# Second attention's first batch begun inside the last batch of the linear attention

**Trace summary.** How to read it: one execution, slowest core, us unless ns; L and a number is a source line. 1 busy time by engine, 2 the same in 40 slices (tenths; PEclk the granted TensorE clock), 3 DMA queues, 4 the chain that set the end, 5 groups by cost and what they waited for, 6 DMA issues and landing times. The chain is left out here.

```text
span 2124.9 us, 39009 instructions
## 1 busy us (share of the span) xinstructions
PE 1848.9 (87%) x12520; PEld 1017.7 (48%) x12520; DVE 1515.6 (71%) x3845; ACT 924.2 (43%) x1694; POOL 685.9 (32%) x852
## 2 busy tenths in 40 slices
PE   4899999999949995999999993799999999679990
PEld 2543333333238884466666672223333332268880
DVE  2678988888446664788888762878889888346665
ACT  1046666666812221444444441066666666512220
POOL 2221333331336663222222111222333331246660
PEclk9679999999969997899999996699999999889995
DMA  8436343331012224011110005436333330023227
GB/s 192 78 53 134 62 76 68 64 62 30 23 63 72 72 72 156 21 41 41 41 41 31 12 12 108 87 66 142 67 62 68 65 61 19 29 90 122 81 69 247
DMA packets 146420, 154.13 MB, mean 73 GB/s; under 512 B 18828, under 2 KB 134540, under 8 KB 145868
## 3 DMA queue, kind: packets, MB, share of 16 engines
q1 hardware_dynamic: 122406, 107.60, 22.8%
q0 software_dynamic: 12928, 34.49, 4.9%
q10 hardware_dynamic: 10886, 9.55, 2.0%
HBM read 86.75 MB, written 58.34 MB: 68 GB/s over the span
## 5 line engine op out<-in xcount | busy, mean ns | idle before, releaser
L615 DVE TENSOR_REDUCE f_M<-bank 128x1 f32<-128x512 f32 x1024 | 672.4, 685 | 186.9 <-PE bank L898 176.8
L525 ACT ACTIVATE f_PT<-bank 128x512 f32<-128x512 f32 x1024 | 565.9, 607 | 264.2 <-PE bank L917 259.5
L898 PE MATMUL bank<-f_KS,f_QS 96*128 96x512 bf16 x1024 | 410.2, 406 | 56.7 <-DVE f_M L615 27.1
L917 PE MATMUL bank<-f_QS,f_KS 99*128 99x512 bf16 x1024 | 382.9, 387 | 28.1 <-ACT f_PT L525 16.8
L917 PEld LDWEIGHTS bank<-f_QS,f_KS 99*128 99x128 bf16 x1024 | 100.0, 100 | 390.4 <-ACT f_PT L525 277.3
L927 PE MATMUL bank<-f_PT,f_V 128*32 128x512 f32 x2048 | 273.0, 603 | 0.0
L898 PEld LDWEIGHTS bank<-f_KS,f_QS 96*128 96x128 bf16 x1024 | 102.0, 100 | 178.6 <-DVE f_M L615 112.5
L1359 POOL TENSOR_TENSOR la_V<-la_VP,gate 128x512 f32<-128x512 f32 x32 | 41.2, 1287 | 309.7 <-ACT la_VP L1393 309.7
L1164 PE MATMUL bank<-f_room,f2m_gT 128*128 x568 | 137.8, 386 | 0.2
L1164 PE MATMUL bank<-f_room,f1m_gT 128*128 x568 | 137.7, 386 | 0.1
L454 POOL DMA_INDIRECT routed_rows<-f_AO,f_rows_i x128 | 123.5, 965 | 42.1 <-issue 42.1
(11 more groups left out here) (255 smaller groups left out, 3062.0 us busy)
## 6 DMA issues: line engine op xcount, KB each, us to landing
f_QS<-q_parts SPq DMA_DIRECT2D x192, 64.0 KB
f_KS<-k_parts SPq DMA_DIRECT2D x168, 64.0 KB
xr<-f_xr SPq DMA_DIRECT2D x16, 512.0 KB, 3.2
f_room<-in_L_ffn_w SPq DMA_DIRECT2D x2, 4096.0 KB, 21.2
fc_rows<-expert_rows SPq DMA_DIRECT2D x16, 512.0 KB, 10.9
la_rows<-expert_rows POOLq DMA_DIRECT2D x14, 512.0 KB, 5.2
q_parts<-f_q SPq DMA_DIRECT2D x16, 384.0 KB, 2.5
k_parts<-f_k SPq DMA_DIRECT2D x16, 384.0 KB, 2.5
```

Source lines behind the costliest of these rows:

```text
L525: act.activation(PT[:, i % 8, :], score_bank(e, i)[:, :], ACT.Exp).then_inc(probs_ready, 1)
L615: dve.tensor_reduce(M[:, t, h:h + 1], SCM[(a * SC + i) % 3][:, :], AX.X, ALU.max).then_inc(scm_drained, 1)
L898: pe.matmul(SCM[(a * SC + i) % 3][:, :], QS[par][0:K_MAX, h, t * P:(t + 1) * P], KS[par][0:K_MAX, h, :], start=True, stop=True).then_inc(s ...
L917: pe.matmul(score_bank(a, i)[:, :], KS[par][0:K_EXP, h, t * P:(t + 1) * P], QS[par][0:K_EXP, h, :], start=True, stop=True).then_inc(sce_fi ...
```

**Starting point.**

| what | value |
|---|---|
| time, median of 3 runs | 2122.82 us (2121.97 to 2124.51) |
| profiled execution: its time | 2126.62 us |
| profiled execution: its span | 2124.9 us, 39009 instructions |
| busy: PE, DVE, ACT, POOL | 1848.9, 1515.6, 924.2, 685.9 us |
| mean granted TensorE clock | 0.928 |
| 1280 to 1290 us: PE busy, granted clock | 3.00 us, 0.90 |
| 1290 to 1300 us: PE busy, granted clock | 1.57 us, 0.50 |
| 1300 to 1310 us: PE busy, granted clock | 8.10 us, 0.74 |
| 1310 to 1330 us: PE busy | 0.00 us |
| 1330 to 1340 us: PE busy, granted clock | 7.17 us, 0.50 |

**Task.**

```python
x = x + 0.5 * ffn(layernorm(x), ...)      # "f1"
x = x + attn(layernorm(x), ...)           # "la"
x = x + 0.5 * ffn(layernorm(x), ...)      # "f2"

def ffn(hs, ...):                         # 16 heads, 8 values of each head, 8 experts, 2 of them chosen
    Q, K, V = hs @ q_w + q_b, hs @ k_w + k_b, hs @ v_w + v_b
    ao = softmax(Q[..., :8] @ K.T / sqrt(8)) @ V
    mla_out = pad(ao) @ o_w + o_b
    combine = top_2(softmax(mla_out @ router_w + router_b))
    return hs + 0.3 * sum_e combine[e] * (gelu(mla_out @ w1[e] + b1[e]) @ w2[e] + b2[e])

def attn(x, ...):                         # 8 heads of 64, segments of 64 tokens, a memory carried along
    q, k, v = x @ Wq, x @ Wk, x @ Wv      # per segment:
    att_mem = (elu(q) + 1) @ mem / ((elu(q) + 1) @ z)
    att = gate * att_mem + (1 - gate) * softmax(q @ k.T / 8) @ v
    return concat(att) @ Wo
```

**Patch.** The front of f2's first batch is moved into `attention_pass`. Its input is loaded once the linear attention's batch 4 has been stored; its statistics and norm stand in the slots 2 and 3 of the last batch but one; its transposes and its projections of Q, K and V stand in slot 0 of the last batch; VectorE splits Q there and GpSimd splits K. GpSimd also writes the constant rows of the stacks by memset (before: by DMA) and zeroes the V tile. The stacks and V lie in three tiles of memory that `attention_pass` uses before as `qk0`, `sqk0` and `rows`. `attend_and_route` of f2 then starts with its second turn. In both attentions the memsets of V and of `zero_rows` go from VectorE to GpSimd.

```diff
@@ attend_and_route
         def run_turns(eng, turn, after_first=None, after_second=None, after_third=None):
-            turn(None, None, START, None)
+            if not begun:
+                turn(None, None, START, None)
...
-            load(START)
+            load(START + 1 if begun else START)
...
+            for v in fresh:                       # GpSimd; fresh is V[1:] if begun, else both
+                pool.memset(v[:, :, :, :], 0.0).then_inc(v_zeroed, 1)
+            pool.memset(zero_rows[:, :, :], 0.0).then_inc(init, 1)
...
             act.wait_ge(init, INIT)
-            fill_constant_rows(act, START % 2)
+            if not begun:
+                fill_constant_rows(act, START % 2)
...
-            dve.memset(zero_rows[:, :, 0:LAT], 0.0)
...
-            for i in range(2):
-                last = dve.memset(V[i][:, :, :, :], 0.0)
...
@@ attention_pass, SyncE
-            for b in range(B):
+            for b in range(B - 1):
...
+                if b == XB:
+                    sp.dma_start(NX[:, :, :], x_out[0]...).then_inc(n_x_loaded, 16)
+            sp.wait_ge(n_xr_ready, NEXT + 1)
+            sp.dma_start(xr[0]..., NXR[:, :, :]).then_inc(n_xr_stored, 16)
+            sp.wait_ge(n_q3_ready, NEXT + 1)
+            sp.dma_start(q_scr.rearrange("c r t -> r c t"), q3).then_inc(n_split_stored, 16)
+            sp.wait_ge(n_k3_ready, NEXT + 1)
+            sp.dma_start(k_scr.rearrange("c r t -> r c t"), k3).then_inc(n_split_stored, 16)
+            sp.wait_ge(n_constant_rows, 3 * 16 * 2)
+            sp.wait_ge(n_split_stored, NEXT * 32 + 32)
+            for half_of in range(2):              # 24 DMAs of 64 KB
+                for n, (i, j) in enumerate(TERMS):
+                    for to, source in ((QS, q_scr[i]), (KS, k_scr[j])):
+                        sp.dma_start(...).then_inc(n_half_loaded[half_of], 16)
+            sp.wait_ge(n_xr_stored, NEXT * 16 + 16)
+            sp.wait_ge(last_stored, 16)
@@ attention_pass, GpSimd, behind its slots
+            pool.wait_ge(rows_read, B)
+            pool.memset(shared[2][:, :], 0.0).then_inc(n_zeroed, 1)       # 128 x 2048 f32
...
+            pool.wait_ge(am_filled, TILES - T)
+            for i in range(2):
+                pool.memset(shared[i][0:K_MAX, :], 0.0).then_inc(n_constant_rows, 16)   # 96 x 4096 f32
+            pool.memset(KS[K_MAX:K_MAX + PARTS, :, :], 1.0).then_inc(n_constant_rows, 16)   # 3 x 8192 bf16
+            pool.wait_ge(n_constant_rows, 3 * 16 * 2)
...
+            pool.tensor_tensor(NXR, NHS, half, ALU.mult); pool.tensor_tensor(NXR, NXR, NX, ALU.add)
+            pool.wait_ge(filled["mem"], B * U)
+            pool.wait_ge(n_k_ready, NEXT + 1)     # and four operations on 128 x 512 that split K
@@ attention_pass, TensorE
                 make(b, t, "A")
+                if (b, t) == (B - 1, 0):
+                    turn_next()                   # 8 transposes 128 x 128
                 if g is not None:
                     recall(g)
                 make(b, t, "B")
                 if before is not None:
                     project_out(before)
+                if (b, t) == (B - 1, 0):
+                    project_next()                # Q, K: 2 matmuls each, 128 x 512
                 make(b, t, "C")
                 if g is not None:
                     turn_probabilities(g)
                 make(b, t, "D")
+                if (b, t) == (B - 1, 0):
+                    project_next_v()              # 8 matmuls 128 x 128
@@ attention_pass, ScalarE and VectorE
+                if (b, t) == (B - 1, 0):          # ScalarE: two copies of hsT, then Q and K out of PSUM
...
+            act.wait_ge(y_ready, TILES)           # ScalarE issues the last batch's store
+            act.dma_start(x_out[B - 1]..., X[(B - 1) % XB][:, :, :]).then_inc(last_stored, 16)
...
+                if b == B - 2:
+                    prepare_next(t)               # VectorE: statistics at t == 2, norm at t == 3
+                if (b, t) == (B - 1, 0):
+                    split_next_q()
+                if (b, t) == (B - 1, 1):
+                    evacuate_next_v()
```

More of the change, by code:

```diff
@@ L168, in attend_and_route @@
         q3, k3 = sb("q3", [P, PARTS, S], BF16), sb("k3", [P, PARTS, S], BF16)
-        QS = [sb(f"QS{i}", [K_EXP, H, S], BF16) for i in range(2)]
-        KS = [sb(f"KS{i}", [K_EXP, H, S], BF16) for i in range(2)]
-        V = [sb(f"V{i}", [P, T, H, PV_W]) for i in range(2)]
+        begun = given is not None
+        QS = [given["QS"] if begun else sb("QS0", [K_EXP, H, S], BF16), sb("QS1", [K_EXP, H, S], BF16)]
+        KS = [given["KS"] if begun else sb("KS0", [K_EXP, H, S], BF16), sb("KS1", [K_EXP, H, S], BF16)]
+        V = [given["V"] if begun else sb("V0", [P, T, H, PV_W]), sb("V1", [P, T, H, PV_W])]
         M = sb("M", [P, T, H])
@@ L221, in attend_and_route @@
         small_filled, small_ready, folded = sem("small_filled"), sem("small_ready"), sem("folded")
-        init = sem("init")
-        N_INIT = 3
+        init, v_zeroed = sem("init"), sem("v_zeroed")
+        N_INIT = 4
         INIT = N_INIT * (nth + 1)
+        fresh = V[1:] if begun else V
+        V_BEFORE = 6 * nth
+        V_ZEROED = V_BEFORE + 3 * len(fresh)
         constant_rows = [sem("constant_rows0"), sem("constant_rows1")]
@@ L415, in _ @@
             pool.wait_ge(init, INIT)
+            pool.wait_ge(v_zeroed, V_BEFORE + len(fresh))
+            for v in fresh:
+                for two in range(2):
+                    at = two * PV_S + KPH
+                    pool.memset(v[:, :, :, :].rearrange("p t (g two) c -> p t g two c", two=2)[:, :, :, two, at:at + 1],
+                                1.0).then_inc(v_zeroed, 1)
             if nth == 0:
@@ L539, in begin_folds @@
             def begin_folds():
+                if begun:
+                    return
                 if fold is not None:
@@ L575, in evacuate_v @@
             def evacuate_v(a, par, n):
+                if begun and a == START:
+                    return
                 if n == 0:
+                    if a < START + 2:
+                        dve.wait_ge(v_zeroed, V_ZEROED)
                     wait(dve, pv_used, (a - 1) * SC)
@@ L761, in turn @@
                         steps.end()
-            dve.memset(zero_rows[:, :, 0:LAT], 0.0)
[L764 to L767, removed]
-            for i in range(2):
-                last = dve.memset(V[i][:, :, :, :], 0.0)
[L770 to L778, removed]
+            pads = Steps(dve, dve_pads, nth, 1)
             def split_first_q():
+                if begun:
+                    return
                 s = StepsFrom(dve, dve_first, nth * 3, 3)
@@ L788, in split_first_q, with mark_rows @@
                 dve.tensor_tensor(q3[:, 2, :], qres[:, :], q3[:, 1, :], ALU.subtract).then_inc(q3_ready, 1)
+            def mark_rows():
+                dve.wait_ge(init, INIT)
+                dve.memset(zero_rows[:, :, LAT:LAT + 1], -1.0)
+                dve.tensor_tensor(zero_rows[:, :, LAT + 1], w["rung"][:, 0:E],
+                                  w["spare_row"][:, 0:1].to_broadcast([P, E]), ALU.add)
+                dve.memset(chosen[:, T, :], 0.0)
+                pads.own(dve.tensor_copy(start_row[:, :], w["region"][:, :]))
             def await_biases():
@@ L793, in await_biases @@
                     dve.wait_ge(folded, 2)
-            run_turns(dve, turn, after_first=split_first_q, after_third=await_biases)
+            run_turns(dve, turn, after_first=split_first_q, after_second=mark_rows, after_third=await_biases)
             dve.tensor_copy(pad_i[:, :], start_row[:, :]).then_inc(pads_ready, 1)
-            s.end()
+            pads.end()
             make_tables(dve)
@@ L1267, in sem @@
             return new_sem(f"{tag}_{name}")
-        R = sb("rows", [P, T, 2, D])
+        R = shared[2][:, :].rearrange("p (t n d) -> p t n d", n=2, d=D)
         X = [sb(f"x{i}", [P, T, D]) for i in range(XB)]
@@ L1276, in attention_pass @@
         hsT = sb("hsT", [P, DC, S])
-        qk = [sb(f"qk{i}", [P, QK, S]) for i in range(2)]
-        sqk = [sb(f"sqk{i}", [P, QK, S]) for i in range(2)]
+        qk = [shared[0][:, :].rearrange("p (n s) -> p n s", s=S), sb("qk1", [P, QK, S])]
+        sqk = [shared[1][:, :].rearrange("p (n s) -> p n s", s=S), sb("sqk1", [P, QK, S])]
         low = sb("low", [P, 2, S])
@@ L1291, in attention_pass @@
         attT = sb("attT", [P, KC, P])
+        half, zero = sb("half", [P, T]), sb("zero", [P, 1])
         x_loaded, y_ready, y_stored = [sem(f"x_loaded{i}") for i in range(XB)], sem("y_ready"), sem("y_stored")
@@ L1305, in attention_pass, with ffn_sem @@
         init = sem("init")
-        INIT = 7
+        INIT = 9
+        NEXT, PARTS, LATENT = B, 3, ffn["q_w"].shape[2]
+        FH = LATENT // kph
+        TERMS = [(0, 0), (1, 0), (2, 0), (0, 1), (1, 1), (0, 2)]
+        K_TERMS, K_MAX = len(TERMS) * kph, 96
+        q_scr, k_scr, _ = scratch
```

(126 more changed lines are left out.)

19 lines of the change are left out of this document (14 added, 5 removed).

**Effect.** New time over old: 0.9928, so faster.

The kernel after took 2108.82 us (median, 2106.24 to 2109.83), against 2122.64 us before: a ratio of 0.9928, 95% interval 0.9915 to 0.9942. That is 13.8 us gained, half of the 27.7 us that were forecast, and the time lies above the forecast range. The profiled execution took 2108.78 us, with a span of 2107.0 us.

A forecast was written before the change was run, and what follows sets the result against it. The prediction took the boundary's serial chain of 46.1 us as the bound: -46.1 + 3.4 + 7 + 1 + 2.5 + 3 + 1.5 = -27.7, so 2095.0 us, range 2084.0 to 2106.0.

The forecast's parts named there:

- That the front leaves the boundary: Between linear attention's last output and second attention's first score: all 46.1 us leave the path except last store and block switch, 3.4 us.
- The 3 us in it for the collision: At the end of the linear attention: the stack loads' DMAs collide with the last store, allowed 3 us.
- TensorE's own added work: Slot 0 of the linear attention's last batch: projections of Q, K, V and transposes lengthen busy TensorE by 7 us.
- The norm and V's evacuation on VectorE: Norm in the batch before the last, and V's evacuation, on VectorE: may add 1 us.
- GpSimd's list: Idle GpSimd in the last batch: memsets about 17 us, residual and split about 9, from about 1253 to near 1279 us.
- The rival in which GpSimd runs at half speed: GpSimd's list at half speed against VectorE, or late: stacks near 1330 again, plus 7 us TensorE, 2130 us; slower chance 0.03.
- The stacks should be in time, narrowly: Before the second attention: store and 24 loads take 15 us, ending near 1296, when linear attention, store and switch are just done.
- The wait for the second batch's input: Start of the second attention's block: VectorE stands for input issued only at the block's start, 2 to 3 us.
- A loss of 1 to 2 us in the first attention: First attention: ScalarE's constant rows wait for longer GpSimd memsets, 1 to 2 us lost.

**Why the gain was half of the forecast.**

The main cause of the measured outcome: the change put new work of GpSimd beside new work of VectorE. The four norm instructions of the moved front, 1.38 us on VectorE before, stood behind GpSimd's memsets and took 10.41 us, and the last batch of the linear attention grew by 19.3 us where 8 were forecast. Behind this stall lay a second limit of nearly the same length: the next block waits for the store of the last output, and this store lands late while the 24 loads of the stacks are in flight.

- That the front leaves the boundary: right. The 46.1 us between last output and first score became 7.0; 6.4 were forecast for the last store, its collision with the loads, and the switch of blocks. The 3 us in it for the collision were right by luck (the store took 6.3 us, and 3.0 with the loads out of its way): the stall had pushed the store to where the loads were nearly done. With the memsets moved behind the splits of Q and K it took 16.6 us.
- TensorE's own added work, estimated at 7 us: right in size. With the memsets moved behind the splits, the linear attention is 6.5 us longer than before (38.9 us against 32.4 from the last batch's first scores to the last output), VectorE's new work included.
- The norm and V's evacuation on VectorE, "may add 1 us": this step failed. The norm's four tensor_scalar took 10.41 us in place of 1.38, for each stood until a GpSimd instruction beside it had ended, the memsets of 3.58 us above all. TensorE idled 7.78 us for it. Its granted clock, 1.00 (2.4 GHz) until 1255 us, fell while it idled, and was 0.50 (1.2 GHz) from 1260 to 1266 us; the eight transposes of the new front took 1.97 us there, and 1.40 us at a granted clock of 1.00 with the memsets moved. Q's split on VectorE, beside GpSimd's residual and split of K, stretched from 2.24 us to 6.2, and later TensorE rows were slow too (3.21 us for a projection of 1.99, mostly at a granted clock of 0.50). With the memsets moved away, all of that together was worth 12.8 us of the linear attention; with the same memsets in place but the norm and the casts in forms with two inputs, 7.3 us.
- GpSimd's list, to end near 1279 us: right. Its memsets took 16.1 us of the 17 forecast, and its split of K ended at 1277.6. The rival in which GpSimd runs at half speed did not come about; it was VectorE that stood.
- "The stacks should be in time, narrowly": right for the part that the first score waits for, by a working that failed, and this is the second failed step. The 15 us for 24 loads were read up to the first score of the kernel before, at 1330.29 us, but that score waits for the first 12 loads only, which had landed at 1330.19; all 24 had landed at 1340.61, 25.5 us after the first issue. After, the first 12 had landed at 1295.20 us, near the forecast 1296, and all 24 at 1307.68. The loads so stayed in the store's way for some 12 us more than forecast. With the memsets moved behind the splits the kernel took 2105.34 us, only 3.5 us less than after: the output was ready 12.8 us earlier, and the store took most of that back. With the loads issued from two queues and the norm still stalled it took 2105.15 us. Only what dealt with both gave the forecast size: constant rows written by DMA, which frees the norm and starts the loads 8.7 us earlier, took 2096.64 us; memsets moved and half of the bytes loaded (half of that batch's scores left out), 2094.56 us.
- The wait for the second batch's input, 2 to 3 us: right, 2.40 us.
- A loss of 1 to 2 us in the first attention: not seen. The scores of its first exponentials start at 126.7 us before and at 125.3 to 127.2 us in the kernel after and the six other kernels.

With measured terms the sum from the last batch's first scores to the first exponentials of the second attention is -46.1 + 7.0 + 19.3 + 1.9 = -17.9 us, the 1.9 being what the stretch from first score to first exponentials grew by (53.5 us to 55.3). The medians show -13.8. The profiled execution of before, 2126.62 us, was 4.0 us above its median, so the difference of the two traces holds that much too; where in it those 4 us lie is not shown.

The trace of before had both warnings. A norm step on VectorE (L95, 128x4) next to GpSimd's gating of V took nearly seven times its least time, in the tile view of `la_sd` (ns: least, median, greatest):

```profile
L95 DVE TENSOR_SCALAR la_sd<-la_sd x8: 170/1141/1149, 841.9 to 1197.1; 128x4 f32<-128x4 f32 x8
```

And its DMA share stood at 0.76 from 1333 to 1336 us and at 0.56 to 0.58 from there to 1345, when the scores had long begun: the second half of the loads was still under way until 1340.61, beside the constant rows of the second stack.

What stays open: how the 12.8 us divide between the norm, the splits and the slower clock, and why the loads from SyncE's and GpSimd's queues together ended after 20 us and not sooner; neither was tried by itself.

**What to carry to other kernels.**

Work handed to an idle GpSimd is not free for VectorE: look first, in the tile view, at what VectorE runs beside it, and whether least and median of those instructions already differ. When a chain is moved beside another, price both chains to their ends. A transfer's time is read up to its own landing; the start of the next step gives only the part that this step waits for. A store at the end of a block meets all transfers that are still in flight, even those that nobody waits for yet. Removing the longer of two nearly equal chains gains only their difference, so an expected gain that is missing may need two repairs at once, and each alone looks like a failed theory.

**What the runs showed of the hardware.**

- A GpSimd memset of 3 partitions by 8,192 bf16 took 6.96 us, one of 96 by 4,096 f32 3.58 us: 0.85 and 0.87 ns per column. In these rows the columns count, not the partitions or the bytes.
- VectorE's multiplication of two SBUF inputs (L1659, two instructions) took 1.38 us beside a memset, 1.39 us with GpSimd idle, and 3.95 us beside GpSimd's multiplication and addition that read SBUF (5.18 us in the run with the constant rows by DMA).
- SyncE's queue loading 8 partitions at a time kept the DMA share at 0.56 to 0.59; SyncE's and ScalarE's queues together, with nothing beside such loads, at 0.55; 24 loads took 25.5 us by these two (constant rows beside them from the fifth us on) and 27.3 us by the one. SyncE's and GpSimd's queues together took 20.3 us, with a share of 0.89 from 1284 to 1286 us. The Trainium skill, "DMA: Bandwidth & Descriptors", section "Rules for kernel authors", says that an outermost dimension below 16 confines a DMA to at most that many engines. The share near one half agrees. So does the store that ran beside the loads with the memsets moved behind the splits: eight of its sixteen landings came within 2.8 us of its issue, and the other eight 15.8 to 16.6 us after it. A load with another outer dimension was not tried.
